# One engine block for three stages of a transformer layer, and the last head's result in two column halves

## The chip, the cores and the metric

The kernel runs on the 8 cores of one Trainium2 chip, one program on all of them and no exchange between them. A core has five engines that are named here: TensorE (PE, with its weight loads PEld), VectorE (DVE), ScalarE (ACT), GpSimd (POOL) and SyncE (SP), which issues nearly all DMAs. The metric is the device time of the slowest core in microseconds (us). Each engine works through its own list in order; engines meet at semaphores.

## The reference

Four sequences of 2048 rows with 512 features, 16 heads of 32:

```python
x = x + 0.5 * ffn(layernorm(x))          # one int8-quantised matmul, scale, bias
x = x + attention(layernorm(x))          # Wq, Wk, Wv, rope, softmax(q k / sqrt(32)) v, Wo
x = x + 0.5 * ffn(layernorm(x))
# ffn: x_q = round(x2d / (amax / 127)); acc = x_q @ weight_q.T; acc * x_scale * weight_scale + bias
```

## The kernel before

Each core has one half of a sequence as its own 1024 queries, and computes keys and values for all 2048 rows. `program` (L1186) calls three functions in turn. Each of them ends its setup with `block = ctx.enter_context(nc.Block())` and writes one list per engine into that block: L342 in `feed_forward_and_projections`, L789 in `attention`, L1099 in `output_and_feed_forward`. At the end of a block every engine branches away (L1219 behind the first stage, L1227 behind the second) and waits at a barrier of all five engines before its list in the next block begins.

- **Stage 1** (`feed_forward_and_projections`): feed-forward and projections for 16 tiles of 128 rows. Late in it TensorE already forms score rows for heads 0 and 1 (`max_scores`, L172), whose maxima VectorE takes (`maximum`, L215); PE may be two slots ahead of DVE. The first 6 of head 1's 16 slots (`AHEAD`) are done there, the rest by `attention`, which counted its own semaphores from zero. SP's last transfers are the rows of minus the maximum of head 0 (`load_rows_of_minus_max`, L211). DVE's list ends with a wait for all its maxima, SP's with waits for the last loads.
- **Stage 2** (`attention`): 16 heads of 16 key tiles, in 8 pairs. In a pair PE forms four exponent scores (`exp_scores`, L975), four max-score products of the next head (L172), and the products with V of the pair before (`times_v`, L983: four column groups of 256 queries, two matmul records each). ACT takes the exponentials (L917); POOL and PE add them up (L950, L991). The first list entry of DVE is a memset of ones (L825) for which PE waits before its first matmul; ACT's first is an exponential of one column, which loads the table of Exp (L889); POOL's first are two memsets (L179). At the end of the last head DVE inverts the sums (L879, 256 columns), multiplies (L883), ACT copies the result to a rounded high part (L923), and DVE subtracts to get the low part (L885). Meanwhile PE adds output-projection terms of five of the eight row tiles (`early_term`, L1007; the last block of features, L1067).
- **Stage 3** (`output_and_feed_forward`): the last head's three terms for tiles 0 to 4, all terms for tiles 5 to 7 (L1181), and for each tile the residual (L1120), statistics (L1125, L1130), a square root on ACT (L68), normalisation, quantisation (L96), transposes on PE (L103), products (L118), scaling (L127) and the store. The residual of tile 0 is the first work of it on DVE; the square root needs another ACT table than Exp.

The last head's 1024 queries stand as four partition groups of 32 by 256 columns, so before the change tile g is group g // 2, column half g % 2 (`wo_terms`).

Of the kernel before, what the change touches and what calls it, by code (L numbers as in the profile page):

```python
# [8 lines left out]

# [15 lines left out]
P = 128  # L25
E = 512
KC = E // P
H = 16
# [14 lines left out]
def memory(nc, ctx, phase):  # L43
    return (lambda name, shape, dt: ctx.enter_context(nc.sbuf_tensor(phase + name, shape, dt)),
            lambda name: ctx.enter_context(nc.semaphore(phase + name)),
            lambda name, shape, dt: ctx.enter_context(nc.psum_tensor(phase + name, shape, dt)))
# [92 lines left out]
AHEAD = 6  # L139

# [118 lines left out]
def feed_forward_and_projections(nc, d, keep, ctx):  # L259
    T, S, M = memory(nc, ctx, "p1_")  # L260
# [42 lines left out]
    unit, evac = S("unit_done"), S("unit_evacuated")  # L303
# [4 lines left out]
    a_done, a_used, nm_done = S("max_scores_done"), S("max_scores_used"), S("minus_max_done")  # L308
    m_split, m_turn, m_row = S("minus_max_split"), S("minus_max_turned"), S("minus_max_rows_loaded")
    wo_loaded, bo_loaded, k_ones = S("wo_loaded"), S("o_bias_loaded"), S("k_rows_of_ones_ready")  # L310
    wo_hi_done, wo_split = S("wo_hi_done"), S("wo_split")
# [25 lines left out]
    def scores_bank(n):  # L337
        return p_f[:] if n % 2 == 0 else p_tq[:]
# [4 lines left out]
    block = ctx.enter_context(nc.Block())  # L343

    @block.sync
    def _(sp):
# [67 lines left out]
        sp.wait_ge(bo_loaded, 16)  # L414
        sp.wait_ge(m_row, 16 * N_ROWS)

    @block.vector
    def _(dve):
        dve.memset(statistic(sm, STATS - 1, 31), 1.0).then_inc(root_ready, 1)
        dve.memset(m_parts[:], 0.0).then_inc(root_ready, 1)  # L420

# [100 lines left out]
        dve.wait_ge(a_used, SLOTS + AHEAD)  # L522

    @block.scalar
    def _(act):
# [46 lines left out]
    @block.gpsimd  # L572
    def _(pool):
# [43 lines left out]
    @block.tensor  # L617
    def _(pe):
# [58 lines left out]


# [4 lines left out]
EARLY_BANKS = 5  # L683


def wo_terms(keep, g, kinds):
# [7 lines left out]
    if "last head" in kinds:  # L694
        quarter, cols = slice(g * P // QUERIES * HD, (g * P // QUERIES + 1) * HD), slice(g * P % QUERIES, g * P % QUERIES + P)
# [6 lines left out]
def attention(nc, d, keep, ctx):  # L702


    T, S, M = memory(nc, ctx, "p2_")
# [30 lines left out]
    ones = T("ones", [P, HD], F32)  # L736
# [9 lines left out]
    x1o_done, exp_table = S("x1_plus_o_bias_done"), S("exp_of_identity_done")  # L746
    ready, k_ones = S("ones_ready"), S("k_rows_of_ones_ready")
    qk_loaded = [S(f"qk_loaded{u}") for u in range(U)]
    a_done, a_used = S("max_scores_done"), S("max_scores_used")
    nm_done, m_split, m_turn = S("minus_max_done"), S("minus_max_split"), S("minus_max_turned")  # L750
# [542 lines left out]
```

## Time and profile before

| | us |
|---|---|
| median of 3 runs | 686.98 (686.77 to 689.13) |
| the profiled execution's own time | 686.12 |
| its span on the slowest core (core 3) | 683.6 |
| spans of the 8 cores | 678.9 to 683.6 |
| PE busy on core 3 | 632.9 (93%) |
| DVE, ACT, POOL busy | 498.0, 374.4, 529.3 |

The span runs from a core's first to its last instruction; 2.5 us of the profiled execution lie around it. A timeline row gives start, duration, engine, line, operation, result and operands, a count, and in brackets how long the engine stood idle before and what released it. The granted clock is a share of 2.4 GHz: 1.00 is 2.4 GHz and 0.50 is 1.2 GHz.

### The profile page before, as it was taken

Reading aid. Unit: us, or ns where it says so; the run is one execution under the profiler, and the core shown is the slowest. Engines: PE = TensorE matmul, PEld = TensorE weight load, DVE = VectorE, ACT = ScalarE, POOL = GpSimd, SP = SyncE. Lnnn points to the kernel's source line nnn. Section 1 sums busy time; section 2 is a strip of 40 time slices with the busy share of each in tenths; the row PEclk is TensorE's granted clock in tenths of the full one; section 3 lists DMA queues with packets and bytes.
Section 4 is the critical chain, followed back from the end, with each engine's and each line's share of the span. In section 5 each row is a group of like instructions: output and inputs, shape, how many; then the busy total and the mean of one; then the engine's idle time right before and its main releaser. Section 6 shows DMA issues by size and latency. Waiting matters only on the chain. (4 is left out here: it accounts for less than half of the span.)

```text
span 683.5 us, 15463 instructions; the slowest of 8 cores (678.9 to 683.6 us)
## 1 busy us (share of the span) xinstructions
PE 632.9 (93%) x4680; PEld 404.6 (59%) x4680; DVE 498.0 (73%) x689; ACT 374.4 (55%) x701; POOL 529.3 (77%) x311
## 2 busy tenths in 40 slices
PE   0689999989989999999999999999999999898874
PEld 0367777767856665665666565566656566465631
DVE  3987678638968678778787777777787877375674
ACT  2564343421167667666666676676666767753222
POOL 1967768927579999999999999898898898901245
PEclk9999999999999999999999999999999999998995
DMA  8910324374661220320311303303203000000012
GB/s 244 297 49 0 118 80 159 153 201 148 192 151 47 47 70 10 79 71 10 75 48 37 71 15 73 71 10 80 65 16 71 10 10 2 9 9 9 1 47 78
DMA packets 24335, 50.09 MB, mean 73 GB/s; under 512 B 4960, under 2 KB 7520, under 8 KB 22816
## 3 DMA queue, kind: packets, MB, share of 16 engines
q1 hardware_dynamic: 24256, 49.11, 25.8%
q8 instruction: 41, 0.67, 0.4%
q14 instruction: 38, 0.31, 0.2%
HBM read 31.79 MB, written 14.68 MB: 68 GB/s over the span
## 5 line engine op out<-in xcount | busy, mean ns | idle before, releaser
L917 ACT ACTIVATE p_exponentials<-banks 128x512 f32<-128x512 f32 x512 | 277.3, 595 | 126.6 <-PE banks L975 126.1
L215 DVE TENSOR_REDUCE maxima<-banks 128x1 f32<-128x1024 f32 x234 | 276.1, 1217 | 91.5 <-PE banks L172 91.5
L950 POOL TENSOR_TENSOR p_exp_sums<-p_exp_sums,p_exponentials 128x1024 f32<-128x1024 f32 x120 | 283.4, 2390 | 0.9 <-ACT p_exponentials L917 0.2
L983 PE MATMUL banks<-p_exponentials,v 128*32 128x256 f32 x2048 | 137.7, 387 | 0.0
L983 PEld LDWEIGHTS banks<-p_exponentials,v 128*32 128x32 f32 x2048 | 53.8, 109 | 68.2 <-issue 46.3
L975 PE MATMUL banks<-rows_of_head 98*128 98x512 f32 x256 | 87.7, 424 | 2.4 <-DVE p_ones L825 2.4
L975 PE MATMUL banks<-p_q_rows,p_k_rows 98*128 98x512 f32 x256 | 88.0, 425 | 1.8 <-ACT p_exponentials L917 1.8
L950 POOL TENSOR_TENSOR p_exp_sums<-p_exponentials 128x1024 f32<-128x1024 f32 x30 | 70.8, 2382 | 23.1 <-ACT p_exponentials L917 23.1
L172 PE MATMUL banks<-p_k_rows,p_q_rows 96*128 96x512 f32 x256 | 69.8, 394 | 0.0
L975 PEld LDWEIGHTS banks<-p_q_rows,p_k_rows 98*128 98x128 f32 x256 | 43.8, 191 | 35.8 <-issue 30.6
L975 PEld LDWEIGHTS banks<-rows_of_head 98*128 98x128 f32 x256 | 43.8, 190 | 34.4 <-issue 29.0
L172 PE MATMUL banks<-rows_of_head 96*128 96x512 f32 x212 | 58.8, 399 | 0.0
L172 PEld LDWEIGHTS banks<-p_k_rows,p_q_rows 96*128 96x128 f32 x256 | 48.3, 189 | 11.3
L172 PEld LDWEIGHTS banks<-rows_of_head 96*128 96x128 f32 x212 | 40.5, 191 | 9.7 <-issue 0.3
L436 DVE SCALAR_TENSOR_TENSOR p_rope_products<-p_ps_unit,p_qk_bias,p_cos_sin_cos 128x1024 f32<-128x1024 f32 x24 | 30.6, 1276 | 19.3 <-PE p_ps_unit L649 16.1
L589 POOL TENSOR_TENSOR p_rotated_then_lo<-p_rotated_then_lo,p_rotated_hi 128x1024 f32<-128x1024 f32 x12 | 28.7, 2393 | 11.9 <-ACT p_rotated_hi L529 11.8
L595 POOL TENSOR_TENSOR p_rotated_then_lo<-p_rope_products 128x512 f32<-128x512 f32 x12 | 15.5, 1295 | 18.7 <-DVE p_rope_products L436 18.7
L529 ACT ACTIVATE p_rotated_hi<-p_rotated_then_lo 128x1024 fp32r<-128x1024 f32 x12 | 12.7, 1055 | 31.5 <-POOL p_rotated_then_lo L596 31.5
L991 PE MATMUL banks<-p_exponentials,p_ones 128*32 128x256 f32 x496 | 29.7, 379 | 0.0
L649 PE MATMUL p_ps_unit<-p_x_normed_T_hi,wqk_hi 128*128 128x512 f32 x96 | 28.4, 418 | 0.0
L852 DVE RECIPROCAL p_one_over_sum<-p_sum 128x128 f32<-128x128 f32 x30 | 28.3, 944 | 0.0
L103 PE MATMUL p_ps_xqT<-identity_f,p_x_normed 128*128 128x128 f32 x64 | 12.4, 329 | 17.0 <-ACT p_x_normed L96 17.0
(132 smaller groups left out, 821.7 us busy)
## 6 DMA issues: line engine op xcount, KB each, us to landing
p_k_rows<-scratch_k SPq DMA_DIRECT2D x24, 256.0 KB, 4.5
rows_of_head<-scratch_k SPq DMA_DIRECT2D x21, 256.0 KB, 4.5
scratch_k<-p_rotated_hi SPq DMA_DIRECT2D x8, 512.0 KB, 3.0
scratch_k<-p_rotated_then_lo SPq DMA_DIRECT2D x8, 512.0 KB, 4.0
p_cos_sin_cos<-in_rope SPq DMA_DIRECT2D x4, 768.0 KB, 9.9
rows_of_head<-scratch_q SPq DMA_DIRECT2D x24, 128.0 KB, 4.6
p_q_rows<-scratch_q SPq DMA_DIRECT2D x24, 128.0 KB, 4.7
x<-in_x SPq DMA_DIRECT2D x8, 256.0 KB, 12.2
```

What stands on the lines that cost most here:

```text
L172: mm = pe.matmul(out[:, c, :], q_rows[0:ROWS, r // 2 * P:(r // 2 + 1) * P], k_rows[0:ROWS, (2 * (r % 2) + c) * 512:(2 * (r % 2) + c + 1) * ...
L215: dve.tensor_reduce(mx[:, h % 2, r // 2, r % 2:r % 2 + 1], scores, AX.XY, ALU.max).then_inc(used, 1)
L436: dve.scalar_tensor_tensor(prod[:, half], src, bqk[:, j // 2, col:col + 1], rope[:, m % 2, half:half + 2], ALU.add, ALU.mult).then_inc(eva ...
L589: pool.tensor_tensor(rr[:, r % 2], rr[:, r % 2], rh[:, r % 2], ALU.subtract).then_inc(rope_lo, 1)
L595: pool.tensor_tensor(rr[:, r % 2, 0], prod[:, 0, 0], prod[:, 1, 0], ALU.subtract).then_inc(roped, 1)
L649: mm = pe.matmul(p_u[:, k % 2, :], lhs, rhs, start=(i == 0), stop=(i == len(terms) - 1))
L852: dve.reciprocal(rden[:, cols], den[:, cols]).then_inc(inverted, 1)
L917: act.activation(ex[:, kt % RING, c * 512:(c + 1) * 512], p_b[:, half % E_BANKS, :], ACT.Exp, scale=SCALE).then_inc(exp_done, 1)
L950: pool.tensor_tensor(dst, first, ex[:, k % RING, :], ALU.add).then_inc(added, 1)
L975: pe.matmul(p_b[:, half % E_BANKS, :], ka[h % U][0:ROWS + 2, kt * P:(kt + 1) * P], qa[h % U][0:ROWS + 2, c * 512:(c + 1) * 512], start=Tru ...
L983: mm = pe.matmul(p_o[c * HD:(c + 1) * HD, :], v_all[:, kt, h * HD:(h + 1) * HD], ex[:, kt % RING, c * QC:(c + 1) * QC], start=(kt == 0), s ...
L991: mm = pe.matmul(p_d[c * HD:(c + 1) * HD, :], ones[:], src[:, c * QC:(c + 1) * QC], start=start, stop=stop, skip_group_check=True)
```

## The change

All three functions now return their five engine lists (`Engines`), and `program` writes them one behind the other into a single block. The semaphores live for the whole program, and those that two stages use are shared, so counts run on. In place of the barriers stand waits: PE waits for the evacuation of all projection units but the last, for the ones beside the keys and for the rows of minus the maximum; SP and POOL wait for all evacuations; SP for the split of Wo; in stage 3 PE waits for the last head's rows of Wo and for its low part, half by half. The memset of ones moves to the program's start. ACT loads Exp behind its last work of stage 1, and the square root's table right behind its last exponential. The two score buffers of stage 1 trade places, so that the alternation runs on into attention.

In the last head the queries are placed in another order (`queries_of`): column half 0 holds tiles 0 to 3, half 1 tiles 4 to 7. Inverting, multiplying, copying and subtracting are done for each half, and tiles 0 to 3 wait for the first alone.

```diff
+def last_columns(half):
+    return slice(half * P, (half + 1) * P)
...
-        quarter, cols = slice(g * P // QUERIES * HD, (g * P // QUERIES + 1) * HD), slice(g * P % QUERIES, g * P % QUERIES + P)
+        quarter, cols = slice(g % 4 * HD, (g % 4 + 1) * HD), last_columns(g // 4)
...
+        def last_low_part(half):
+            cols = last_columns(half)
+            dve.wait_ge(last_hi_done, half + 1)
+            dve.tensor_tensor(o_last_lo[:, cols], o_out[:, cols], o_last_hi[:, cols], ALU.subtract).then_inc(
+                last_lo_done, 1)
...
-        dve.reciprocal(rden[:], p_d).then_inc(inverted, 1)
         dve.wait_ge(pv_done, NT * H)
         dve.wait_ge(o_stored, 16 * N_STORES * (H - 1))
-        dve.wait_ge(inverted, PIECES * (H - 1) + 1)
-        dve.tensor_tensor(o_out[:], p_o, rden[:], ALU.mult).then_inc(o_norm, 1)
-        dve.wait_ge(last_hi_done, 1)
-        dve.tensor_tensor(o_last_lo[:], o_out[:], o_last_hi[:], ALU.subtract).then_inc(last_lo_done, 1)
+        for half in range(2):
+            cols = last_columns(half)
+            dve.reciprocal(rden[:, cols], p_d[:, cols]).then_inc(inverted, 1)
+            if half:
+                last_low_part(0)
+            dve.wait_ge(inverted, PIECES * (H - 1) + half + 1)
+            dve.tensor_tensor(o_out[:, cols], p_o[:, cols], rden[:, cols], ALU.mult).then_inc(o_norm, 1)
+        last_low_part(1)
...
-        act.activation(o_out[:, 0:1], keep["id_f"][:, 0:1], ACT.Exp).then_inc(exp_table, 1)
+        act.activation(keep["table"][:, 0:1], keep["id_f"][:, 0:1], ACT.Exp)
...
+        act.activation(keep["table"][:, 0:1], keep["id_f"][:, 0:1], ACT.Sqrt)
         act.wait_ge(o_stored, 16 * N_STORES * (H - 1))
...
-        act.wait_ge(o_norm, H)
-        act.activation(o_last_hi[:], o_out[:], ACT.Copy).then_inc(last_hi_done, 1)
+        for half in range(2):
+            cols = last_columns(half)
+            act.wait_ge(o_norm, H + half)
+            act.activation(o_last_hi[:, cols], o_out[:, cols], ACT.Copy).then_inc(last_hi_done, 1)
...
+        def queries_of(h, src, c):
+            if h < H - 1:
+                return src[:, c * QC:(c + 1) * QC]
+            return src.rearrange("p (half c q) -> p c half q", half=2, c=4)[:, c]
...
-        pe.wait_ge(ready, 1)
+        pe.wait_ge(evac, len(ORDER) - 1)
...
+            if t == 0:
+                pe.wait_ge(keep["wo_last_loaded"], 16 * 2 * 4)
             for gw in WO_IN_STEP.get(t, ()):
+                if gw % 4 == 0:
+                    pe.wait_ge(keep["last_lo_done"], 2 + gw // 4)
...
+        block = whole.enter_context(nc.Block())
+        @block.sync
+        def _(sp):
+            first.sync(sp)
+            second.sync(sp)
+            third.sync(sp)
```

The other four engines follow in the same way. On PE, at the end of stage 1 and the start of attention, there stood before (`p_ps_xqT` and `p_ps_ffn_then_scores` are the two score buffers of stage 1, `rows_of_head` the operands of heads 0 and 1):

```order
L172 MATMUL p_ps_xqT<-rows_of_head_45 128x512 [waits p1_max_scores_used]
L172 MATMUL p_ps_xqT<-rows_of_head_45 128x512
L1219 UNCONDITIONAL_BRANCH
L961 UNCONDITIONAL_BRANCH [waits barrier_Pool_Activation_PE_DVE_SP_release]
L975 MATMUL banks<-rows_of_head_43 128x512 [waits p2_ones_ready]
L975 MATMUL banks<-rows_of_head_43 128x512
L172 MATMUL banks<-rows_of_head_45 128x512 x4
```

and there stands now:

```order
L177 MATMUL p_ps_ffn_then_scores<-rows_of_head_45 128x512 [waits a_used]
L177 MATMUL p_ps_ffn_then_scores<-rows_of_head_45 128x512
L980 MATMUL banks<-rows_of_head_43 128x512 [waits evac,k_ones,m_row]
L980 MATMUL banks<-rows_of_head_43 128x512
L177 MATMUL banks<-rows_of_head_45 128x512 [waits a_used]
L177 MATMUL banks<-rows_of_head_45 128x512
L177 MATMUL banks<-rows_of_head_45 128x512 [waits a_used]
L177 MATMUL banks<-rows_of_head_45 128x512
```

The two branches and the barrier's wait are gone; the first exponent scores follow the last max scores with three waits of their own, and the next max scores wait for DVE slot by slot.

On DVE, at the end of the last head, before:

```order
L876 TENSOR_TENSOR attention_out_T_lo<-attention_out_T,attention_out_T_hi 96x512 [waits p2_o_hi_done]
L879 RECIPROCAL p_one_over_sum<-banks 128x256 [waits p2_o_normalised,p2_sum_done]
L883 TENSOR_TENSOR p_o_out<-banks,p_one_over_sum 128x256 [waits p2_tile_done,p2_o_stored,p2_sum_piece_inverted]
L885 TENSOR_TENSOR o_last_lo<-p_o_out,o_last_hi 128x256 [waits p2_o_of_last_head_hi_done]
L1227 UNCONDITIONAL_BRANCH
L1109 UNCONDITIONAL_BRANCH [waits barrier_Pool_Activation_PE_DVE_SP_release]
```

and now:

```order
L875 TENSOR_TENSOR attention_out_T_lo<-attention_out_T,attention_out_T_hi 96x512 [waits p2_o_hi_done]
L882 RECIPROCAL p_one_over_sum<-banks 128x128 [waits p2_o_normalised,p2_sum_done,p2_tile_done,p2_o_stored]
L886 TENSOR_TENSOR p_o_out<-banks,p_one_over_sum 128x128 [waits p2_sum_piece_inverted]
L882 RECIPROCAL p_one_over_sum<-banks 128x128
L844 TENSOR_TENSOR o_last_lo<-p_o_out,o_last_hi 128x128 [waits last_hi_done]
L886 TENSOR_TENSOR p_o_out<-banks,p_one_over_sum 128x128 [waits p2_sum_piece_inverted]
L844 TENSOR_TENSOR o_last_lo<-p_o_out,o_last_hi 128x128 [waits last_hi_done]
L1133 TENSOR_TENSOR p_x_tile<-banks,x 128x512 [waits p3_wo_done,x1o_done]
```

Three operations of 256 columns became six of 128, the second inversion stands ahead of the first low part, and the residual of tile 0 (L1133) follows with no barrier between.

On ACT, behind the last exponential, before:

```order
L921 ACTIVATE attention_out_T_hi<-attention_out_T 96x512 [waits p2_o_stored]
L921 ACTIVATE attention_out_T_hi<-attention_out_T 96x512
L923 ACTIVATE o_last_hi<-p_o_out 128x256 [waits p2_o_normalised]
L1227 UNCONDITIONAL_BRANCH
L1143 UNCONDITIONAL_BRANCH [waits barrier_Pool_Activation_PE_DVE_SP_release]
L68 ACTIVATE p_statistics<-p_statistics 128x1 [waits p3_norm_statistics] x2
```

and now:

```order
L920 ACTIVATE table_warmed<-identity_f 128x1
L923 ACTIVATE attention_out_T_hi<-attention_out_T 96x512 [waits p2_o_stored]
L923 ACTIVATE attention_out_T_hi<-attention_out_T 96x512
L927 ACTIVATE o_last_hi<-p_o_out 128x128 [waits p2_o_normalised] x2
L72 ACTIVATE p_statistics<-p_statistics 128x1 [waits p3_norm_statistics] x2
```

The activation that loads the square root's table stands ahead of the two copies of the last feature block instead of at the first square root of stage 3.

## Rows read from the trace of the kernel before

**Rows 1.** Busy table of core 3, a stretch of one head's length: us, engines, clock.

```profile
410.00:437.40 27.40, 27.40 (x243) 16.50 (x241) 21.18 (x21) 18.34 (x35) 26.18 (x15) 1.00 0.21 49
```

**Rows 2.** Timeline of core 3 at the first boundary: start, us, engine, what, [idle before].

```profile
188.18 0.63 PE L172 MATMUL p_ps_xqT<-rows_of_head 96*128 96x512 f32 x2
...
189.28 1.22 DVE L215 TENSOR_REDUCE maxima<-p_ps_xqT 128x1 f32<-128x1024 f32 x1
...
190.85 3.54 POOL L179 MEMSET p_k_rows<- 2x2048 f32 x2 [1.82 <-POOLq L1219]
...
190.86 1.28 ACT L889 ACT_TABLE_LOAD   x1 [7.32 <-PEq L1219]
...
191.16 1.18 PE L975 MATMUL banks<-rows_of_head 98*128 98x512 f32 x2 [2.36 <-DVE p_ones L825]
...
197.21 4.69 POOL L950 TENSOR_TENSOR p_exp_sums<-p_exponentials 128x1024 f32<-128x1024 f32 x2 [2.82 <-ACT p_exponentials L917]
...
202.94 1.07 PE L983 MATMUL banks<-p_exponentials,v 128*32 128x256 f32 x16
```

**Rows 3.** The instruction behind SP's wait for them: ns, first and last start in us.

```profile
L415 SPq EVENT_SEMAPHORE  x1: 17/17/17, 187.6 to 187.6; - x1
```

**Rows 4.** Busy table of core 3 behind the first boundary.

```profile
196.00:199.00 3.00, 3.00 (x11) 1.74 (x13) 1.96 (x2) 1.44 (x4) 1.79 (x1) 0.50 0.94 216
```

**Rows 5.** Timeline of core 6 at the first boundary.

```profile
190.28 0.71 PE L975 MATMUL banks<-rows_of_head 98*128 98x512 f32 x2 [2.36 <-DVE p_ones L825]
...
198.22 1.07 PE L983 MATMUL banks<-p_exponentials,v 128*32 128x256 f32 x16
```

**Rows 6.** Timeline of core 2, first boundary and third stage.

```profile
187.95 0.63 PE L172 MATMUL p_ps_xqT<-rows_of_head 96*128 96x512 f32 x2
...
199.73 1.07 PE L983 MATMUL banks<-p_exponentials,v 128*32 128x256 f32 x16
...
644.94 0.90 PE L103 MATMUL banks<-identity_f,p_x_normed 128*128 128x128 f32 x4 [2.36 <-ACT p_x_normed L96]
```

**Rows 7.** Timeline of core 3, end of attention and third stage's first matmul.

```profile
629.50 1.15 ACT L921 ACTIVATE attention_out_T_hi<-attention_out_T 96x512 fp32r<-96x512 f32 x2
...
632.39 1.76 DVE L879 RECIPROCAL p_one_over_sum<-banks 128x256 f32<-128x256 f32 x1 [1.48 <-PE banks L991]
...
634.36 0.40 PE L1067 MATMUL banks<-wo_hi,attention_out_T_hi 96*128 96x512 f32 x1
...
634.77 0.42 ACT L923 ACTIVATE o_last_hi<-p_o_out 128x256 fp32r<-128x256 f32 x1 [4.13 <-DVE p_o_out L883]
...
635.29 0.43 DVE L885 TENSOR_TENSOR o_last_lo<-p_o_out,o_last_hi 128x256 fp32r<-128x256 f32 x1 [0.61 <-ACT o_last_hi L923]
...
637.56 0.39 PE L1067 MATMUL banks<-wo_hi,attention_out_T_lo 96*128 96x512 f32 x1
...
638.27 0.46 PE L1181 MATMUL banks<-wo_last_hi,o_last_hi 32*128 32x512 f32 x1 [0.32 <-PEq L1227]
```

**Rows 8.** Timeline of core 3, first tile of the third stage.

```profile
641.16 1.28 ACT L68 ACT_TABLE_LOAD   x1 [5.97 <-DVE p_statistics L1130]
...
645.38 0.20 ACT L68 ACTIVATE p_statistics<-p_statistics 128x1 f32<-128x1 f32 x1 [2.72 <-DVE p_statistics L1130]
...
646.68 0.63 PE L103 MATMUL banks<-identity_f,p_x_normed 128*128 128x128 f32 x4 [2.38 <-ACT p_x_normed L96]
```

**Rows 9.** The page's group of a 128-column reciprocal.

```profile
L852 DVE RECIPROCAL p_one_over_sum<-p_sum 128x128 f32<-128x128 f32 x30 | 28.3, 944 | 0.0
```

**Rows 10.** Timeline of core 3, then core 6, a wait in the last head.

```profile
621.74 2.90 PE L1007 MATMUL banks<-wo_hi,attention_out_T_lo 128*128 128x512 f32 x6 [2.23 <-DVE attention_out_T_lo L845]
...
617.04 1.62 PE L1007 MATMUL banks<-wo_hi,attention_out_T_lo 128*128 128x512 f32 x6 [2.23 <-DVE attention_out_T_lo L845]
```

**Rows 11.** Spans and mean granted clock of cores 2 and 3.

```profile
core 2: 683.5 us, clock 0.979
...
core 3: 683.6 us, clock 0.979
```

More of the change, by code:

```diff
@@ L10 @@
+from collections import namedtuple
 from contextlib import ExitStack
@@ L413, in _, with vector @@
                 sp.wait_ge(s, 16 * ((len(ROTATED) + 1 - b) // 2))
[L414 to L418, printed above, removed]
+    def vector(dve):
         dve.memset(statistic(sm, STATS - 1, 31), 1.0).then_inc(root_ready, 1)
         dve.memset(m_parts[:], 0.0).then_inc(root_ready, 1)
+        dve.memset(keep["ones"][:], 1.0).then_inc(keep["ones_ready"], 1)
         def nothing():
@@ L615, in _, with tensor @@
         pool.wait_ge(wo_split, 1)
-    @block.tensor
-    def _(pe):
+    def tensor(pe):
         pe.wait_ge(small_loaded, 16 * 2)
@@ L698, in wo_terms, with attention @@
     return terms
-def attention(nc, d, keep, ctx):
-    T, S, M = memory(nc, ctx, "p2_")
+def attention(nc, d, keep, ctx, whole):
+    T, S, M = memory(nc, ctx, whole, "p2_")
     v_all, oT, x1_all, bo = (keep[n] for n in ("v", "oT", "x1", "bo"))
@@ L820, in _, with vector @@
         sp.wait_ge(o_stored, 16 * N_STORES * (H - 1))
-        sp.wait_ge(wo_last_loaded, 16 * 2 * 4)
-    @block.vector
-    def _(dve):
-        dve.memset(ones[:], 1.0).then_inc(ready, 1)
+    def vector(dve):
         def next_maximum(h, r):
-            dve.wait_ge(a_done, SLOTS * (h - 1) + r + 1 - AHEAD)
+            dve.wait_ge(a_done, SLOTS * h + r + 1)
             maximum(dve, h, r, p_a[:, r % 2], mx, a_used)
@@ L1107, in _, with vector @@
             sp.wait_ge(out_stored[b], 16 * (N3 // 4))
-    @block.vector
-    def _(dve):
+    def vector(dve):
         for t in range(STEPS):
@@ L1141, in _, with scalar @@
                     work()
-    @block.scalar
-    def _(act):
+    def scalar(act):
         for t in range(STEPS):
@@ L1196, in program @@
             "m_turned": T("minus_max_parts_turned", [P, SQUARE], F32),
+            "ones": T("ones", [P, HD], F32), "table": T("table_warmed", [P, 8], F32),
         }
+        for name in (*MAXIMA_SIGNALS, "evac", "bo_loaded", "k_ones", "wo_split", "ones_ready", "x1o_done",
+                     "wo_last_loaded", "last_hi_done", "last_lo_done"):
+            keep[name] = whole.enter_context(nc.semaphore(name))
         at = nc.sbuf_base
@@ L1219, in program @@
         with ExitStack() as ctx:
-            feed_forward_and_projections(nc, d, keep, ctx)
+            first = feed_forward_and_projections(nc, d, keep, ctx, whole)
         T("space_of_wo_hi_and_lo", [P, 2, KC, E], F32R)
@@ L1225, in program, with _ @@
         keep["banks"] = whole.enter_context(nc.psum_tensor("banks", [P, N3, E], F32))
-        for phase in (attention, output_and_feed_forward):
-            with ExitStack() as ctx:
-                phase(nc, d, keep, ctx)
+        with ExitStack() as ctx:
+            second = attention(nc, d, keep, ctx, whole)
+        with ExitStack() as ctx:
+            third = output_and_feed_forward(nc, d, keep, ctx, whole)
+        block = whole.enter_context(nc.Block())
[4 more added lines that the diff above has]
+            third.sync(sp)
+        @block.vector
+        def _(dve):
+            first.vector(dve)
+            second.vector(dve)
+            third.vector(dve)
+        @block.scalar
+        def _(act):
+            first.scalar(act)
+            second.scalar(act)
+            third.scalar(act)
+        @block.gpsimd
+        def _(pool):
+            first.gpsimd(pool)
+            second.gpsimd(pool)
+            third.gpsimd(pool)
+        @block.tensor
+        def _(pe):
+            first.tensor(pe)
+            second.tensor(pe)
+            third.tensor(pe)
 def head_columns():
```

127 lines of the change are left out of this document (62 added, 65 removed).

## The prediction

> **What bounds the kernel now.** I read the table of cores first (cores 2 and 3 end last, within 0.1 us [rows 11]), then the busy table by stretches of one head, then the timeline at the two places where a block ends. In a head from the middle of attention PE is busy for all 27.40 us of 27.40 at clock 1.00, POOL for 26.18, and DVE and ACT have room [rows 1]. So attention runs at PE's pace, and what lets PE into attention earlier moves all that follows. At the first boundary the reader is to see PE with nothing to do: its last max scores of stage 1 end at 188.18 + 0.63 = 188.81, its first exponent scores start at 191.16, and the row puts 2.36 us of idle time down to the memset of ones, DVE's first entry behind the barrier [rows 2]. Then comes the larger loss: from 196 to 199 the granted clock is 0.50, that is 1.2 GHz, while PE is busy all the time [rows 4]. Core 6 has the same 2.36 us gap, and yet it needs only 198.22 - 190.28 = 7.94 us from its first exponent score to the second group of products with V, where core 3 needs 202.94 - 191.16 = 11.78 [rows 2, 5]. The difference of 3.84 us is the price of the low clock on core 3. At the second boundary PE is hardly idle: 0.32 us before its first matmul of stage 3 [rows 7]. But there the first square root loads its table for 1.28 us while DVE waits, and PE then stands 2.38 us before the transposes of tile 0 [rows 8].
>
> **The change part by part.**
>
> *The first barrier.* I follow PE's new list from 188.81 on. Its waits: the rows of minus the maximum have landed when SP's wait for them is over, at 187.6 [rows 3], 1.2 us before PE asks; the evacuations it asks for are done earlier still, since the last but one lies ahead of DVE's last maxima. So the first two exponent scores follow the last max scores at matmul pace: two in 0.63 us, where one alone lasts about 0.40 [rows 2, 7], so one every 0.23. The first two max scores behind them use a buffer whose maximum is read by then; the second two need DVE's maximum that starts at 189.28 and lasts 1.22 [rows 2], so they wait until about 190.55 instead of 189.55: 1.0 us of idle time in place of 2.36. From there DVE has 1.22 us per maximum and two maxima per pair, 2.44, against PE's pair of about 3.05 (8 matmuls of 512 columns x 0.23 = 1.84, and 16 records of products with V, 1.07 [rows 2], and the turn between them), so DVE catches up: the first pair's scores are out at 191.5, a wait of about 0.5 for the exponentials (three score banks) and 0.4 for DVE's next maximum follow, the first products with V come at about 193.9 and the second at about 196.9. ACT holds nothing up: its table load of 1.28 now lies in the 7.32 us that it idles today before 190.86 [rows 2]. On core 3 the second products thus move from 202.94 to 196.9: **6.0 us**. Of these 2.2 are gap and table load together, since core 6, without the clock loss, needs 198.22 - 190.28 + 2.36 = 10.3 from the end of stage 1, and I get 196.9 - 188.8 = 8.1; 3.8 are the clock.
> The bounds: if PE waited at none of these places, the stretch would be 1.84 + 3.05 + 1.84 = 6.7 and the gain 7.4; if each wait doubled (1.9 more), 4.1.
>
> *What queues behind.* POOL's first entries, two memsets of 3.54 us [rows 2], now wait for the last evacuation (about 189.4, just behind the 189.28 above), so end at 192.9; its first addition, at 197.21 today, starts when tile 2's exponentials are there, about 193.8. That is 3.4 us earlier, less than PE's 6.0. POOL needs 26.18 of 27.40 us in a head [rows 1], so it cannot make up much, but nor does PE need it to: core 6 has today nearly the distance between POOL and PE that I expect, and its list of waits names none for POOL from 190 to 245 us. I take 0, with up to 0.5 as a bound. SP's loads for head 2 are issued a little earlier (SP waits for the evacuations), ahead of the copies of Wo's rows as before; nobody needs them before head 1. The memset of ones moves to the start, where DVE waits for its first tile: 0.
>
> *The last head in two halves.* Today the inversion starts at 632.39 and the low part ends at 635.29 + 0.43 = 635.72 [rows 7]. Half an inversion costs 0.94 [rows 9] instead of 1.76, half of the multiply, copy and subtraction I take at 0.3 against 0.42 and 0.43 whole. Half 0: 632.4 + 0.95 + 0.3 = 633.7; the copy runs beside the second inversion, which ends at 634.7; low part 635.0. Half 1: multiply 635.3, copy 635.7, low part 636.1; at full prices 636.8. So half 0 comes 0.7 earlier and half 1 0.4 later than the whole today. Neither is worth anything: from 634.36 to 637.79 PE is busy with the fifteen matmuls of the last feature block [rows 7], which stand ahead of the last head's terms in its list, before and now. That is the cover; if it were gone, half 0's 0.7 would be the gain. PE's 160 records of this head (16 tiles and 4 sums, 8 each) read their 256 columns as two runs of 128. No row shows PE reading so; I take 0, as the columns are the same, and see the rivals.
>
> *The square root's table.* Its 1.28 us move from tile 0's chain to ACT's place behind the last exponential, ahead of the two copies that start at 629.50 [rows 7]: these then start at about 631.1, POOL's and DVE's low parts behind them move by as much, and the inversion perhaps by 0.1, since it starts at 632.39 behind DVE's part. PE asks for DVE's low part at 634.36, so the load is covered by 1.9 us there. In stage 3 the load was on the path: for tile 1 the root starts at 645.38 with no load, for tile 0 the load began at 641.16, and PE's 2.38 us before the transposes at 646.68 ended with ACT [rows 8]. Gain **1.28**, as PE's idle time there is larger.
> The Trainium skill (ScalarE: Activation LUTs, "What ACT_TABLE_LOAD costs") puts a switch at 1283 ns for the load and some 1380 ns of draining, 2.66 us in all. By it the sum would be 1.4 us larger; the row shows a load of 1.28 on an engine that had been idle [rows 8], so the row decides.
>
> *The second barrier.* PE's next matmul could follow at 637.56 + 0.23 = 637.79 instead of 638.27 [rows 7]: **0.4** (0.3 to 0.5). Together with the table 1.7.
>
> *The sum.* Core 3: 683.6 - 6.0 - 1.7 = 675.9. But the slowest core counts. Core 2 lost less at the first boundary: from 187.95 + 0.63 = 188.58 to 199.73 are 11.15 us [rows 6], and 8.1 leave a gain of only 3.05; 683.5 [rows 11] - 3.05 - 1.7 = 678.7. It fell again at the transposes of tile 0, 0.90 us where core 3 takes 0.63, behind the same 2.36 us wait [rows 6, 8]; that wait shrinks by the 1.28, so I take one fall off, priced like the one in the last head, where six products take 2.90 on core 3 and 1.62 on core 6 [rows 10]: 1.3. That gives 677.4. The last head's 2.23 us wait stays, and with it chance. I take 677.0 for the slowest core, 6.6 less than 683.6. The profiled run's 686.12 would become 679.5; the median of the runs shown is 0.86 above the profiled run, so I predict 686.98 - 6.6 = **680.4 us**.
>
> **The rivals.**
> *The clock falls anyway* (0.13). PE still stops two or three times in its first 5 us, 1.9 us in all, and short stops are no safeguard: the same 2.36 us cost core 3 its clock and not core 6 [rows 2, 5]. Against it: each stop is at most 1.0. If core 3's loss stays, 680.4 + 3.8 = 684.2 us. The Trainium skill (TensorE: Matmul & The Clock Gate, "What's actually happening") says that the monitor behind the clock runs freely and is not reset by the kernel; the two cores agree with that, and it is why this rival is a matter of chance.
> *The waits replace the barrier* (0.05): PE is held by the maxima or the minus-maximum rows until about 191, and falls as now. Then only the second boundary is left: 686.98 - 1.7 = 685.3. Against it stand 187.6 and 189.28 [rows 2, 3].
> *The split operand is slow* (0.04), the case on the other side: if two runs of 128 cost PE twice the time, 160 records x 1.07 / 16 = 0.067 make 10.7 us in the last head, where PE has little idle time: 680.4 + 10.7 = 691.1. It decides from 6.6 / 160 = 0.04 us a record on. Nothing in the trace speaks for it but that no row excludes it.
> *More than forecast* (0.04): PE finds no wait and no core falls in the last head, 676 or less.
>
> **How the numbers follow.** The forecast has 0.74, for times from 676.8 to 683.5 (the bounds of the first boundary, -1.4 and +1.9, the falls of one core, 1.3 each way). With the rival of the clock the range reaches to 684.3. Half a per cent, 3.4 us, is about what a measurement of this kernel can tell from no change: faster by more means below 683.55. Faster: 0.74 and 0.04, and 0.04 of the clock's rival where the fall is short as on core 2; same: the rest of it and the replaced barrier, 0.14; slower: 0.04.
>
> **What would show it.** Right: PE's idle time before the first exponent score under 0.3 us, clock 1.00 from 188 to 203 on most cores, second products with V about 8 us behind the last max scores of stage 1, no table load in stage 3, PE's wait before the transposes of tile 0 near 1.1. Wrong: a stretch at 0.50 behind the first boundary, PE waiting for POOL in head 0 or 1, the last head's matmuls of 16 records longer than 1.07 at clock 1.00, or PE waiting for the low part of half 0.

## The result, and the profile after

The changed kernel takes 680.63 us in the median (680.10 to 681.38, 4 runs), the kernel before 686.88 beside it: 0.989 of its time, 95% interval 0.9875 to 0.9914. In a second set of runs (e11 below) it was 0.990 (0.9882 to 0.9917). The forecast was 680.4. The profiled run took 681.38, its slowest core 678.8 us. Medians below are those of the undisturbed runs.

The spans of four cores, from the table of cores (us from the first to the last instruction, mean granted clock):

```profile
core 2: 675.6 us, clock 0.990
core 3: 676.7 us, clock 0.984
...
core 5: 678.8 us, clock 0.984
core 6: 674.4 us, clock 0.978
```

Cores 2 and 3, the slowest before [rows 11], are 7.9 and 6.9 us shorter; core 5 ends last. The first boundary on core 5, from its timeline (start, length, engine, line, what, [idle before and what ended it]):

```profile
184.63 1.28 ACT L890 ACT_TABLE_LOAD   x1
...
189.63 0.63 PE L177 MATMUL p_ps_ffn_then_scores<-rows_of_head 96*128 96x512 f32 x2
190.10 0.63 PE L980 MATMUL banks<-rows_of_head 98*128 98x512 f32 x2
...
192.09 0.70 PE L177 MATMUL banks<-rows_of_head 96*128 96x512 f32 x2 [0.89 <-DVE maxima L220]
...
193.86 0.47 PE L980 MATMUL banks<-rows_of_head 98*128 98x512 f32 x1 [0.37 <-ACT p_exponentials L918]
...
195.33 4.73 POOL L956 TENSOR_TENSOR p_exp_sums<-p_exponentials 128x1024 f32<-128x1024 f32 x2 [0.86 <-ACT p_exponentials L918]
...
198.70 1.07 PE L994 MATMUL banks<-p_exponentials,v 128*32 128x256 f32 x16
```

Against [rows 2], exponent scores (L980) follow the last max scores of stage 1 (L177, end 190.26) without a gap, where PE stood 2.36 us. Two stops are left, 0.89 for DVE's maximum and 0.37 for the exponentials. The second products with V come 198.70 - 190.26 = 8.44 us behind, 14.13 on core 3 before [rows 2]. The window that [rows 4] showed at 0.50 now reads, on core 3 (columns as there, the granted clock after POOL):

```profile
196.00:199.00 3.00, 3.00 (x26) 1.79 (x25) 2.31 (x3) 2.14 (x5) 3.00 (x2) 1.00 0.48 110
```

The clock is at 1.00 in place of 0.50, and on all eight cores it stays there behind this boundary. Below, a fall is a drop of the granted clock from 1.00 to 0.50. The end of attention and tile 0 on core 5, the timeline:

```profile
617.51 1.63 PE L1019 MATMUL banks<-wo_hi,attention_out_T_lo 128*128 128x512 f32 x6 [2.22 <-DVE attention_out_T_lo L838]
...
624.09 1.28 ACT L920 ACT_TABLE_LOAD   x1
625.39 0.20 ACT L920 ACTIVATE table_warmed<-identity_f 128x1 f32<-128x1 f32 x1
...
629.13 0.23 DVE L844 TENSOR_TENSOR o_last_lo<-p_o_out,o_last_hi 128x128 fp32r<-128x128 f32 x1
...
630.46 0.29 DVE L844 TENSOR_TENSOR o_last_lo<-p_o_out,o_last_hi 128x128 fp32r<-128x128 f32 x1 [0.51 <-ACT o_last_hi L927]
...
632.03 0.39 PE L1082 MATMUL banks<-wo_hi,attention_out_T_lo 96*128 96x512 f32 x1
632.35 0.52 PE L1195 MATMUL banks<-wo_last_hi,o_last_hi 32*128 32x512 f32 x4
...
637.48 0.39 PE L1195 MATMUL banks<-wo_last_hi,o_last_lo 32*128 32x512 f32 x1
639.65 0.97 PE L107 MATMUL banks<-identity_f,p_x_normed 128*128 128x128 f32 x4 [1.78 <-ACT p_x_normed L100]
...
645.47 1.04 PE L122 MATMUL banks<-ffn_weight,p_x_quantised_T 128*128 128x512 bf16 x4
```

The reader is to see four things. The root's table is loaded at 624.09, behind the last exponential, and not in tile 0's chain. Both low parts of the last head (629.13, 630.46) are there long before PE has done the last feature block (L1082, the last at 632.03). The first product of the last head starts 0.32 behind that, 0.71 before [rows 7]. But PE still waits 1.78 us ahead of tile 0's transposes, and there, not at the first boundary, its clock now falls:

```profile
640.00:642.00 2.00, 2.00 (x7) 1.71 (x7) 1.87 (x8) 1.02 (x3) 1.11 (x1) 0.50 0.00 0
```

That is the busy table of core 5 just behind; seven of eight cores fall there, only core 6 not (it had fallen in the last head, as core 0 had). Tile 1's products (L122) start 18.2 us behind the first product of the last head on the seven, 16.6 on core 6: the fall costs 1.6 up to there. Later core 5 falls once more, from its timeline of PE:

```profile
658.79 0.63 PE L107 MATMUL banks<-identity_f,p_x_normed 128*128 128x128 f32 x4 [2.58 <-ACT p_x_normed L100]
660.26 1.86 PE L122 MATMUL banks<-ffn_weight,p_x_quantised_T 128*128 128x512 bf16 x4 [0.84 <-ACT p_x_quantised_T L115]
```

These products take 1.86 us where those at clock 1.00 take 1.02 to 1.04, and from 660 to the end of core 5 the clock reads 0.50. From tile 1's products to the end it is 27.6 to 27.7 us on every core before the change, 25.8 to 28.2 now, 28.2 on core 5.

**Where the time went**, core 3 before against core 5 after, the last to end in either: end of stage 1's max scores 188.81 to 190.26, +1.45; from there to the second products 14.13 to 8.44, -5.69; to the first product of the last head (638.27 - 202.94 = 435.33; 632.35 - 198.70 = 433.65) -1.68; to the end (45.33; 46.45) +1.12. Sum -4.80, and 683.6 - 678.8 = 4.8. The last two are mixtures. Of the -1.68, 0.4 is the barrier (0.71 to 0.32). The other 1.3 is a fall in the last head that core 3 had before [rows 10] and core 5 did not have now: that is chance, as cores 0 and 6 had it (435.2 from the second products to the last head, 433.6 on the other six). In the +1.12 the shorter chain of tile 0 (8.41 to 7.30) stands against the falls at tile 0 and at 658.79: tile 1's products start 18.22 behind the last head's first product, 17.70 before, and the rest takes 28.23 for 27.63.

### The profile page after: what moved, and what is told of

It is laid out like the page before. It is cut to its first block, busy times and chain, and to the rows that moved or that the text cites. A ratio compares the mean times of both kernels' runs of the same rounds, so it can differ in the third digit from the quotient of the medians.

```text
span 678.8 us, 15468 instructions; the slowest of 8 cores (674.4 to 678.8 us)
## 1 busy us (share of the span) xinstructions
PE 630.0 (93%) x4680; PEld 401.6 (59%) x4680; DVE 500.5 (74%) x692; ACT 374.9 (55%) x703; POOL 528.5 (78%) x311
## 4 chain that ended last, share of the span: by engine, by line
PE 84%; issue 5%; DVE 4%; ACT 2%; DMA 2%; POOL 1%; SPq 1%; DVEq 0%; POOLq 0%; ACTq 0%
PE banks L980 21%; PE banks L994 19%; PE banks L177 16%; PE p_ps_unit L643 13%; PE banks L1002 6%; DMA x<-in_x 2%; PE banks L1019 2%; PE banks L1195 1%; PE p_ps_ffn_then_scores L122 1%; PE p_ps_yT_then_scores L669 1%; PE banks L122 1%; PE p_ps_xqT L177 1%; DVE p_x_normed L84 1%; ACT p_exponentials L918 1%; PE p_ps_xqT L107 1%
## 5 line engine op out<-in xcount | busy, mean ns | idle before, releaser
L980 PE MATMUL banks<-p_q_rows,p_k_rows 98*128 98x512 f32 x256 | 87.3, 422 | 1.9 <-ACT p_exponentials L918 1.9
L980 PE MATMUL banks<-rows_of_head 98*128 98x512 f32 x256 | 86.8, 420 | 0.4 <-ACT p_exponentials L918 0.4
L177 PE MATMUL banks<-p_k_rows,p_q_rows 96*128 96x512 f32 x256 | 69.9, 394 | 0.0
L980 PEld LDWEIGHTS banks<-p_q_rows,p_k_rows 98*128 98x128 f32 x256 | 43.2, 188 | 35.3 <-issue 30.3
L980 PEld LDWEIGHTS banks<-rows_of_head 98*128 98x128 f32 x256 | 43.4, 188 | 31.7 <-issue 26.3
L177 PE MATMUL banks<-rows_of_head 96*128 96x512 f32 x212 | 58.0, 394 | 0.9 <-DVE maxima L220 0.9
L177 PEld LDWEIGHTS banks<-p_k_rows,p_q_rows 96*128 96x128 f32 x256 | 48.2, 189 | 11.5 <-issue 0.3
L177 PEld LDWEIGHTS banks<-rows_of_head 96*128 96x128 f32 x212 | 39.9, 189 | 10.5 <-issue 1.3
L1002 PE MATMUL banks<-p_exponentials,ones 128*32 128x256 f32 x496 | 29.7, 379 | 0.0
```

Source lines behind the costliest of these rows:

```text
L177: mm = pe.matmul(out[:, c, :], q_rows[0:ROWS, r // 2 * P:(r // 2 + 1) * P], k_rows[0:ROWS, (2 * (r % 2) + c) * 512:(2 * (r % 2) + c + 1) * ...
L980: pe.matmul(p_b[:, half % E_BANKS, :], ka[h % U][0:ROWS + 2, kt * P:(kt + 1) * P], qa[h % U][0:ROWS + 2, c * 512:(c + 1) * 512], start=Tru ...
L1002: mm = pe.matmul(p_d[c * HD:(c + 1) * HD, :], ones[:], queries_of(h, src, c), start=start, stop=stop, skip_group_check=True)
```

## The experiments

All start from the changed kernel. Ratios are to the kernel before, with 95% intervals. The runs were made on several chips: e1 to e4 on one, e5 to e8, e9 and e10, e11 and e12 on one each, and the kernel before took 687.45, 687.74, 688.12 and 686.89 beside them (686.88 beside the changed kernel at first). A difference of medians between two chips is therefore uncertain by about 1 us; there the ratios are the better guide.

| run | edit | median us | ratio |
|---|---|---|---|
| changed | none | 680.63 | 0.989 (0.9875 to 0.9914) |
| e1 | first barrier back | 685.57 | 0.997 (0.9956 to 0.9983) |
| e2 | same, PE busy ahead of it | 682.66 | 0.993 (0.9907 to 0.995) |
| e3 | early square root out | 682.28 | 0.993 (0.9913 to 0.9948) |
| e4 | last head whole | 680.53 | 0.991 (0.9888 to 0.9924) |
| e5 | tile 6's terms first | 677.84 | 0.986 (0.984 to 0.9887) |
| e6 | tile 0's wait filled | 679.33 | 0.988 (0.9859 to 0.9909) |
| e7 | low parts earlier | 677.40 | 0.986 (0.983 to 0.9884) |
| e8 | e5 and e7 | 674.49 | 0.982 (0.979 to 0.9842) |
| e9 | last head's stop filled | 678.90 | 0.987 (0.9851 to 0.9883) |
| e10 | second barrier back | 683.18 | 0.993 (0.9914 to 0.9942) |
| e11 | none, again | 680.22 | 0.990 (0.9882 to 0.9917) |
| e12 | e8 again | 675.05 | 0.982 (0.981 to 0.9838) |

**The first barrier (e1, e2).**

```diff
-block = whole.enter_context(nc.Block())   # first, second, third
+with nc.Block() as block: ...             # first
+with nc.Block() as block: ...             # second, third
```

> The changed kernel with a block of its own for the first phase, so that all engines meet once more at the first boundary; the tables, the memset of ones and everything behind stay as changed. My theory (PE's idle time there and the clock that it costs were the gain of 6): PE is idle again for 2.0 to 2.4 us behind its last max scores of stage 1, the granted clock falls to 0.50 within the next 10 us on at least half of the cores, the second products with V come 10 to 14 us behind the last max scores, against 8.4 in the changed kernel, and the median is 3 to 6 above 680.6, 683.6 to 686. Rival 1 (the table load of Exp and the memset behind the barrier were the loss, not the barrier): as the changed kernel, 680.6 within 0.7, clock 1.00. Rival 2 (the idle time alone counts, the low clock was chance): plus 2, 682.6, and clock 1.00 on most cores.

The timeline of PE and DVE on core 2 of e1, and the busy table in the stretch behind:

```profile
187.80 0.63 PE L177 MATMUL p_ps_ffn_then_scores<-rows_of_head 96*128 96x512 f32 x2
...
188.90 1.22 DVE L220 TENSOR_REDUCE maxima<-p_ps_ffn_then_scores 128x1 f32<-128x1024 f32 x1
...
190.81 1.20 PE L980 MATMUL banks<-rows_of_head 98*128 98x512 f32 x2 [2.38 <-PEq L1250]
...
202.32 1.06 PE L994 MATMUL banks<-p_exponentials,v 128*32 128x256 f32 x14
```

```profile
194.00:197.00 3.00, 3.00 (x8) 1.94 (x7) 1.62 (x3) 2.17 (x4) 0.16 (x2) 0.50 0.95 208
```

The stop is back with 2.38 us on every core, though no memset of ones stands behind the barrier any more; the row of before that named the memset [rows 2] named only what came last. DVE's last maximum ends at 190.12, so 1.7 of the stop are DVE's and 0.7 the meeting itself. Where the clock holds (six cores) the second products come 10.3 behind, on cores 2 and 1, where it falls, 13.89 and 12.62. The forecast of a fall on at least half of the cores was too high, the time was inside its range: +4.9. The slowest core counts, so two cores suffice. One thing the expectation had wrong: the table load of Exp came back behind the barrier with its block (at 190.41 on core 2), so e1 restores all of the old boundary but the memset.

e2 adds ten matmuls ahead of the meeting:

```diff
+pe.wait_ge(evac, len(ORDER) - 1)
+for n in range(10):
+    pe.matmul(p_b[:, 0, :], ka[0][0:ROWS, 0:P], qa[0][0:ROWS, 0:512], start=True, stop=True)
```

> The same as the run with the barrier back, but PE multiplies ten blocks of 96x512 that nobody reads (10 x 0.23 = 2.3 us) ahead of the meeting, so that it is busy for most of the time in which it would wait. My theory (idle time ahead of the heavy stretch takes the clock): the same late start of attention as with the barrier alone, but clock 1.00 behind it on all or nearly all cores, second products with V about 10.3 us behind the last max scores that count, 682.0 to 683. Rival (the clock falls for what comes behind the boundary, whatever PE did before): the clock falls on as many cores as with the barrier alone, and the time is that of that run, 683.6 to 686.

Core 3 of e2, timeline of PE:

```profile
186.59 0.63 PE L177 MATMUL p_ps_ffn_then_scores<-rows_of_head 96*128 96x512 f32 x2
187.05 2.43 PE L1088 MATMUL banks<-rows_of_head 96*128 96x512 f32 x10
190.15 0.70 PE L981 MATMUL banks<-rows_of_head 98*128 98x512 f32 x2 [0.66 <-PEq L1256]
...
198.07 1.07 PE L995 MATMUL banks<-p_exponentials,v 128*32 128x256 f32 x16
```

The second products come even later than with the bare barrier and a held clock (198.07 - 187.22 = 10.85 behind the last max scores, 10.3 there), but the clock is 1.00 on all eight cores and the time 2.9 us shorter than in e1, on the same chip. So of the barrier's 4.9 about 2.0 us are lost time (682.66 against 680.63; 680.53 in e4 on the same chip) and 2.9 lost clock. The ten matmuls overran by 0.55 (10.85 against 10.3), so the bare barrier's lost time is nearer to 10.3 - 8.44 = 1.9 and the clock's share up to 0.5 larger. It is PE's idle time that brings the fall: the instructions behind the boundary were the same. In the profiled runs that is 2 of 8 cores against none; the reading rests on the medians of ten and six runs as well, whose intervals do not meet. PE has no stop from 190.15 on, so the table load behind the barrier costs nothing.

**The root's table (e3).**

```diff
-act.activation(keep["table"][:, 0:1], keep["id_f"][:, 0:1], ACT.Sqrt)
```

> The changed kernel without the early square root, so that its table is loaded in tile 0's chain again. My theory: a load of 1.28 us ahead of the first root of the third phase, PE's wait before the transposes of tile 0 grows from 1.78 to about 3.1, and the median is 1.3 above 680.6: 681.9. By the Trainium skill (ScalarE: Activation LUTs, What ACT_TABLE_LOAD costs) it would be 2.7 above: 683.3. Rival (the chain of tile 0 has slack, since DVE waits for tile 0's products behind the terms of tile 6 anyway): 680.6 within 0.4.

ACT and PE on core 0 of e3, timeline:

```profile
634.58 1.28 ACT L72 ACT_TABLE_LOAD   x1 [4.97 <-DVE p_statistics L1142]
...
640.17 1.09 PE L107 MATMUL banks<-identity_f,p_x_normed 128*128 128x128 f32 x4 [3.07 <-ACT p_x_normed L100]
```

From the first product of the last head to the transposes it is 8.58 us on every core, 7.30 in the changed kernel: 1.28, the load and nothing else. The median rose by 1.65, or 1.75 against e4 on the same chip, with intervals that overlap; what is above 1.28 fits the fall behind the longer wait, which lasts longer on four cores (tile 1's products 20.4 to 20.7 behind instead of 18.2). The 2.7 that followed from the Trainium skill (ScalarE: Activation LUTs, "What ACT_TABLE_LOAD costs") did not come: the chain grew by 1.28. In the changed kernel, too, the load of 624.09 ends at 625.37, and the activation behind it (L920) starts at 625.39.

**The halves (e4).** Here DVE and ACT make the last head's result in one piece, PE reads 256 columns in one run, and tile g takes quarter g // 2:

```diff
-quarter, cols = slice(g % 4 * HD, (g % 4 + 1) * HD), last_columns(g // 4)
+quarter, cols = slice(g * P // QUERIES * HD, (g * P // QUERIES + 1) * HD), slice(g * P % QUERIES, g * P % QUERIES + P)
```

> The changed kernel with the last head's result in one piece again, as in the kernel before (one inversion, multiplication, copy and low part, the operand of PE in one run of 256 columns); one block and both table loads stay as changed. My theory: the halves are worth nothing, because PE's fifteen matmuls of the last feature block cover both forms: 680.6 within 0.5, the first product of the last head still right behind the fifteen. Rival 1 (the first half's earlier low part counts): 0.7 slower, 681.3. Rival 2 (the split operand costs PE something in 160 matmuls): faster than 680.6 by 0.5 or more, and 16 matmuls of the last head below 1.07 us.

680.53: the halves are worth nothing that shows in the time, and the split operand costs nothing (16 matmuls of the last head take 1.07 us with it, at clock 1.00). The trace shows a small gain none the less, not by the earlier low part. Core 0 of e4:

```profile
632.08 0.49 PE L1182 MATMUL banks<-wo_last_hi,o_last_hi 32*128 32x512 f32 x1
632.41 0.39 PE L1182 MATMUL banks<-wo_last_lo,o_last_hi 32*128 32x512 f32 x1
...
634.23 0.96 PE L1182 MATMUL banks<-wo_hi,attention_out_T_hi 128*128 128x512 f32 x3
```

The fifteen products of 32 rows take 634.23 - 632.08 = 2.15 here, 1.58 in the changed kernel (632.35 to 633.93, above, with four of them in 0.52): tiles 0 to 3 now take four different quarters of the rows, and these run side by side. From the first product to the transposes it is 7.65 in e4 and 7.30 with the halves.

**The second barrier (e10).** The cut of e1, between the second and the third phase.

> The changed kernel with a block of its own for the third phase, so that all engines meet once more at the second boundary; the square root's table still comes early. My theory: the step from the last matmul of the last feature block to the first term of the last head grows from 0.32 to about 0.7 and the median by 0.4, to 681.0. Rival (the meeting waits for an engine that is late, POOL's last low part or the copies of ACT behind the table load): 681.5 or more.

The median is 683.18, 2.55 above the changed kernel's, which ran on another chip, and about 2 by the ratios; 0.4 was expected. The rival's 681.5 or more came, but no engine was late. Core 6, timeline of ACT and PE:

```profile
626.49 1.28 ACT L920 ACT_TABLE_LOAD   x1
...
635.39 0.53 PE L1195 MATMUL banks<-wo_last_hi,o_last_hi 32*128 32x512 f32 x4 [0.58 <-PEq L1250]
...
638.35 1.28 ACT L72 ACT_TABLE_LOAD   x1 [5.59 <-DVE p_statistics L1143]
```

The step to the first product is 0.97 instead of 0.32 here and on core 5, 1.05 to 1.06 on the other six, so 0.65 to 0.74 for the barrier. The rest is in the main the table: it is loaded twice. A block of its own loads the root's table anew, though nothing changed it since 626.49, and tile 0's chain is 8.55 long, as in e3. The early root is of use only in one block with the third phase. The Trainium skill (ScalarE activation tables: per-element evaluation and per-set limits, "Table sets in the compiler and the runtime") says that the loads are placed per block; the two rows agree.

**What is left: two stops of PE (e5 to e9).** Seven of eight cores fall at tile 0, and tile 6's terms, at half pace, delay tile 0's products. e5 moves those terms ahead:

```diff
-WO_IN_STEP = {0: (0, 1), 1: (2, 3, 4), **{2 + n: (EARLY_BANKS + n,) for n in range(N3 - EARLY_BANKS)}}
+WO_IN_STEP = {0: (0, 1), 1: (2, 3, 4), 2: (5, 6), 4: (7,)}
```

> The changed kernel with one number moved in the third phase: the fifteen terms of tile 6 (3.4 us of PE) go ahead of the transposes of tile 0 instead of behind them, and those of tile 7 stay a step later; the work is the same. In all runs so far PE stops 1.78 us before these transposes, its clock then falls on 7 of 8 cores or on all, and tile 6's terms, at half pace, hold up the products of tile 0, for which DVE waits 2.19 us. My theory: the stop is filled, the clock stays at 1.00 there, the products of tile 0 start about 11.0 us behind the first term of the last head, against 13.1, those of tile 1 about 16.0 against 18.2, and the median is 2 to 3 below 680.6: 678 within 0.5. Rival (the transposes of tile 0 now come 1.7 us later, and all behind them too): 680.6 to 682.

Core 1 of e5, timeline of PE:

```profile
640.02 0.66 PE L107 MATMUL banks<-identity_f,p_x_normed 128*128 128x128 f32 x4
641.52 1.02 PE L122 MATMUL banks<-ffn_weight,p_x_quantised_T 128*128 128x512 bf16 x4 [0.84 <-ACT p_x_quantised_T L115]
```

No wait before the transposes, no fall there on any core, tile 0's products 10.8 behind the first product of the last head (13.1 before), tile 1's 15.9, and 677.84: as forecast. e6, on the same chip, only fills the wait:

```diff
+if gx == 0:
+    for n in range(7):
+        pe.matmul(banks[:, N3 - 1, :], keep["o_hi"][:, 0, 0:P], keep["wo_hi"][:, 0, :], start=True, stop=True)
```

> The changed kernel with seven matmuls of 128x512 that nobody reads (7 x 0.23 = 1.6 us) in PE's stop of 1.78 us before the transposes of tile 0; nothing else moves. It prices the low clock of that place by itself. My theory: the clock stays at 1.00 on all or nearly all cores, the products of tile 0 start 11.8 us and those of tile 1 16.6 us behind the first term of the last head (as on the one core of the changed kernel that kept its clock) against 13.1 and 18.2, and the median is 1.3 to 1.6 below 680.6: 679.2. Rival (the clock falls there whatever PE did just before): 680.6 within 0.4 and the fall as before.

No core falls there, and tile 1's products come 16.6 behind on all. So the fall at tile 0 costs 1.6 up to tile 1's products; that is shown by the trace. The median, 679.33, is 1.3 below the changed kernel's, but their intervals overlap, and by the ratios it is 0.7 to 1.1. e5 is 1.5 faster than e6, again with intervals that overlap; in the trace 0.7 of that is seen at tile 1's products (16.6 to 15.9), which is the order of the work. e7 goes for the stop of 2.22 us in the last head:

```diff
-LOW_PARTS_AT = {3: (0,), 4: (1,), 5: (2,), 6: (3,), 7: (4, 5)}
+LOW_PARTS_AT = {2: (0,), 3: (1,), 4: (2,), 5: (3,), 6: (4,), 7: (5,)}
```

> The changed kernel with DVE's low parts of the attention output one pair of tiles earlier in the last head (the first at pair 2 instead of 3, one in each pair). In every run PE stops 2.22 us for the third of them, and on some cores its clock falls behind that. My theory: the stop is gone and with it the fall: the last head is 2.2 us shorter, the median 2.2 to 3 below 680.6: 678.0. Rival (DVE's additions in this head, on which the ring of exponentials and the last sums wait, come later by as much): 680.6 within 0.5.

Core 2 of e7; the row of 617.51 above now reads, with no idle time:

```profile
613.50 1.54 PE L1019 MATMUL banks<-wo_hi,attention_out_T_lo 128*128 128x512 f32 x6
```

677.40, 3.2 less. From the second products to the last head it is 431.2 on every core, 433.6 to 435.2 in the changed kernel. Unlooked for, only 3 of 8 cores then fell at tile 0 behind the same 1.78. Did the earlier stop have a hand in that fall? e9 fills it and moves nothing:

```diff
+for n in range(18):
+    pe.matmul(p_d, wo_hi[:, 0, 0:P], wo_hi[:, 0, 0:QC], start=False, stop=False, skip_group_check=True)
 pe.wait_ge(o_lo_done, KC - 1)
```

> The changed kernel with eighteen matmuls of 128x256 that nobody reads (about 2 us) in PE's stop of 2.22 us for the third low part in the last head; nothing moves. With that stop moved away (the low parts earlier) the clock fell before tile 0's products on 3 of 8 cores, with it on 7 of 8 or on all, although the wait of 1.78 us there was the same. Theory (a stop some 20 us earlier has a hand in the later fall): no fall in the last head and, as with the low parts earlier, a fall at tile 0's transposes on 4 cores or fewer; median 0.5 to 1.5 below 680.6. Rival (the 3 of 8 were chance or hung on something else that the earlier low parts moved): no fall in the last head, but at tile 0 on 7 or 8 cores, and the median 680.6 within 0.5.

No fall in the last head (433.6 to 433.7 on every core), but 7 of 8 fall at tile 0: the theory that the earlier stop has a hand in that is refuted, and why e7 had 3 stays open. The median, 678.90, is below what either had forecast, 1.7 less than the changed kernel's on another chip; the fall in the last head had cost cores 0 and 6 1.6 there.

> Both moves together: tile 6's terms ahead of tile 0's transposes, and the low parts one pair earlier. If the two stops are independent the gains add: 4 to 6 below 680.6, 675.5 within 1. If the last head's gain is given back in the third phase (the transposes of tile 0 wait for DVE, which then is late for another reason), only the larger of the two is left: 678.

674.49, 6.1 below the changed kernel, against 2.8 and 3.2 for the moves alone: the gains add. No core falls at the first boundary, in the last head or at tile 0. The changed kernel had not run beside these, so both ran once more on one chip:

> The changed kernel itself once more, beside the version with both moves on one chip, so that the two are compared there. Expected as in its first runs: 0.989 of the kernel before, a fall of the clock at tile 0's transposes on 7 cores or more, and none on all but one core at most behind the first boundary. If the fall at tile 0 comes on half of the cores only, its absence on 5 of 8 cores with the low parts earlier was chance.

> Both moves together once more, beside the changed kernel on the same chip: 5.5 to 6.5 us below the changed kernel, 0.98 to 0.982 of the kernel before, and no fall of the clock between the last head and tile 1's products on any core. If the gain of the first run hung on the chip, it is 3 to 4 here.

680.22 and 675.05: a difference of 5.2, a little under the 5.5 to 6.5 expected, with no fall at these three places in e12 and 6 of 8 at tile 0 in e11. The version with both moves beats both kernels. How far 3 of 8 in e7 was chance, 6 of 8 doesn't settle.

## Why the prediction was right or wrong

- **First boundary, -6.0 on core 3: right in mechanism, measured -5.7.** Second products 8.44 behind, forecast 8.1, and two errors offset there: the waits were shorter (0.89 + 0.37 = 1.26 where 1.0 + 0.5 + 0.4 = 1.9 were set), the work between them longer (7.2 where 8.1 - 1.9 leaves 6.2; the bounds' own stretch without waits was 6.7). On core 2 11.15 became 8.48, 2.7 for 3.05. POOL's first addition came earlier and held nobody: from the second products to the stop in the last head it is 418.8 on core 3 before and on core 5 now. The split into gap and clock was tested: e2 against the changed kernel 2.0 (forecast 2.2), e1 against e2 2.9 in the median. On the cores of e1 that fell the fall cost 3.6 and 2.3 (13.89 and 12.62 against 10.3), forecast 3.8 for core 3.
- **The clock falls anyway (0.13): it didn't.** In eleven profiles with the two short stops 3 of 88 cores fell there, in the two with 2.36 to 2.38 us (before, e1) 9 of 16.
- **Halves of the last head, 0: right** (e4). The reason given, cover by the fifteen matmuls, is in the rows. That the new order of quarters shortens PE's work by 0.5 was not seen.
- **Split operand slow (0.04): refuted**, 1.07 per 16.
- **The root's table, 1.28: right**, 1.28 in e3's chain. But it was booked as a gain that stands alone. e10 shows that it needs the one block.
- **Second barrier, 0.4: right in the trace** (0.71 to 0.32); put back into the changed kernel it costs 0.65 to 0.74, and the table with it.
- **The step that failed: the fall at tile 0's transposes taken off core 2, 1.3.** It rested on PE's wait shrinking from 2.36 by 1.28 to about 1.1. The chain did shrink, by 1.11 (8.41 to 7.30), but PE's terms ahead of it got 0.51 shorter by the side-by-side quarters (638.27 to 644.30 before, 632.35 to 637.87 now), so PE arrived earlier and waited 1.78. Behind that the clock fell on seven cores, where it had fallen on five of eight before. Core 2 fell again, so its term was 0 and not -1.3. Cores 3, 4 and 7 had kept their clock there before and lost it now. And a shorter wait is no cure here: in e4 it was 1.58 and all eight fell. The size was about right: the fall is worth 1.6 at tile 1's products.
- **The slowest core: 677.0 forecast, 678.8 found** (678.4 to 679.0 in the other runs). The sum for core 2 gave 677.4, and four differences from it make up core 5's 1.4 more. Core 5's third stage took 46.45 where 46.96 - 1.28 - 1.3 = 44.4 was booked (+2.1, the fall at tile 0 and the later one). Its stage 1 ended 1.7 later, at 190.26. The first boundary took 8.44 for 8.1 (+0.3). And luck took 2.8 off: core 2 had a fall in the last head before (436.81 from the second products to the last head, 434.03 on core 6) that the sum carried along without naming it, and core 5 had none (433.65; the barrier's 0.4 was booked). Core 5 lost its time in stage 1 in its first 50 us (the same transposition of y starts at 50.77 there and at 48.69 on core 3, and the distance stays). That was not forecast, and its cause wasn't tried; e11 has ends from 187.9 to 189.9.
- **Why 680.4 was met all the same:** the span was 1.8 too short, and the median of before, 0.86 above its profiled run, was carried over whole, while the changed kernel's median lies 0.75 below its own. The two errors offset, as the parts of the span had in part done: on core 3, forecast -7.7 and measured -6.9, -1.3 for the fall in the last head that did not come back and -0.6 for an earlier end of stage 1 are luck. The forecast's mechanism holds for the first boundary, the table and the second barrier, but that it lies within 0.3 of the median is chance. The range's lower end, 676.8, does not follow from the bounds that it names either: 680.4 - 1.4 - 1.3 = 677.7.

## What to carry to other kernels

A barrier between phases is priced twice: by the time that PE stands, and by the clock that it may lose behind. Test the second by letting PE do unread work in the stop: what remains is the first. When a chain is shortened, recompute the wait from both ends: an engine that arrives earlier by the same edit eats the gain. A wait is better closed with work that has to be done anyway than with unread work (e5 was 1.5 faster than e6, though their intervals overlap), and every stop of PE of a microsecond or two is a candidate.

## What was not expected of the hardware

- The length of a stop alone did not tell whether the clock falls: 1.57 to 1.80 us ahead of the transposes brought it on 47 of 56 cores (the changed kernel twice, e1, e2, e4, e7, e9), 2.36 to 2.38 at the first boundary on 9 of 16, the 2.2 of the last head on 31 of 80 (ten profiles). No core fell where the stop was filled (e2, e6, e9 at their places) or gone (e5, e8, e12 at tile 0).
- Matmuls of 32 rows in four different quarters of the rows run side by side: four in 0.52 us, one alone 0.39. The Trainium skill (TensorE: Matmul & The Clock Gate, "Why this matters for your kernels") says so of operands that start at partitions 32 apart; the rows agree.
- A table loaded early was loaded again behind the border of a block: 1.28 at 626.49 and 1.28 again at 638.35 (e10).
